# The order in which the sync engine issues the spreads of the k projections and the row maxima

**Profile.** The page is one execution under the profiler, slowest core; times in us unless marked ns, Lnnn a source line. Parts: engine busy times, 40 slices in busy tenths (PEclk is TensorE's granted clock), DMA queues, the critical chain, the costliest instruction groups (busy, mean ns, idle before and its releaser), DMA issues.

```text
span 2451.4 us, 60501 instructions
## 1 busy us (share of the span) xinstructions
PE 2110.8 (86%) x16562; PEld 1476.3 (60%) x16562; DVE 1677.7 (68%) x5864; ACT 1359.9 (55%) x2625; POOL 1329.3 (54%) x2187
## 2 busy tenths in 40 slices
PE   3689888889888899888889888889988889988896
PEld 2346655666666566665666666566666656666665
DVE  5677766777666676766777777677766677667661
ACT  0356555556555566655556555556655556655563
POOL 2345665555565465665555565555565555566453
PEclk6799999999899899999999999999999999999998
DMA  3322333322233232233222333331323322223310
GB/s 87 103 74 70 85 88 95 85 79 66 81 87 95 79 85 62 85 87 94 81 80 65 86 86 97 85 89 57 87 78 97 91 78 70 82 76 95 87 38 27
DMA packets 196073, 197.21 MB, mean 80 GB/s; under 512 B 49818, under 2 KB 170778, under 8 KB 195610
## 3 DMA queue, kind: packets, MB, share of 16 engines
q1 hardware_dynamic: 189524, 175.84, 25.3%
q0 software_dynamic: 6144, 16.79, 2.6%
HBM read 37.85 MB, written 17.83 MB: 23 GB/s over the span
## 4 chain that ended last, share of the span: by engine, by line
PE 65%; SPq 14%; DMA 7%; issue 6%; DVE 4%; POOL 3%; ACT 1%; POOLq 0%; DVEq 0%; ACTq 0%
PE ffn_bank L933 11%; PE pv_bank L865 11%; PE st_bank L824 10%; PE acc_bank L953 10%; SPq L312 9%; PE s_bank L847 9%; PE front_bank L882 3%; PE front_bank L892 3%; DMA q_aug<-m_parts 3%; PE acc_bank L906 3%; DMA inv_denom<-inv_scratch 3%; SPq L339 2%; PE ffn_bank L906 2%; PE front_bank L873 2%; POOL yT L452 1%
## 5 line engine op out<-in xcount | busy, mean ns | idle before, releaser
L581 DVE CUSTOM_DVE_ANT_0 s_bank<-s_bank,mask 128x512 f32<-128x512 f32 (+3 forms) x2048 | 963.6, 510 | 423.7 <-PE s_bank L847 419.5
L508 ACT ACTIVATE prob<-st_bank 128x512 f32<-128x512 f32 x1280 | 729.3, 597 | 411.0 <-PE st_bank L824 409.8
L426 POOL TENSOR_SCALAR_AFFINE_SELECT prob<-prob 128x256 f32<-128x256 f32 (+1 forms) x1280 | 464.5, 372 | 649.8 <-ACT prob L508 641.4
L824 PE MATMUL st_bank<-q_aug,k_aug 112*128 112x128 bf16 (+3 forms) x3584 | 523.5, 252 | 184.8 <-DMA q_aug<-m_parts 150.3
L847 PE MATMUL s_bank<-k_aug,q_aug 102*128 102x512 bf16 (+3 forms) x2048 | 509.5, 311 | 68.3 <-DVE row_max L581 66.6
L824 PEld LDWEIGHTS st_bank<-q_aug,k_aug 112*128 112x128 bf16 (+1 forms) x3584 | 245.0, 100 | 391.5 <-DMA q_aug<-m_parts 159.0
L439 POOL TENSOR_TENSOR h_lo<-h_full,h_hi 128x512 fp32r<-128x512 f32 x256 | 328.5, 1283 | 272.5 <-ACT h_hi L559 271.2
L865 PE MATMUL pv_bank<-prob,v_aug 128*32 128x512 f32 (+3 forms) x4096 | 390.3, 481 | 0.2 <-POOL prob L426 0.2
L555 ACT ACTIVATE h_full<-ffn_bank,b_col 128x256 f32<-128x256 f32 x512 | 214.7, 472 | 181.3 <-PE ffn_bank L933 179.6
L933 PE MATMUL ffn_bank<-x2T_hi,w1T 128*128 128x256 f32 x1024 | 304.9, 327 | 2.7 <-ACT h_full L555 2.6
L581 DVE DVE_READ_ACCUMULATOR2_ANT row_max<- 128x1 f32 x2048 | 282.5, 138 | 0.7
(11 more groups left out here) (111 smaller groups left out, 3025.4 us busy)
## 6 DMA issues: line engine op xcount, KB each, us to landing
q_aug<-parts SPq DMA_DIRECT2D x384, 128.0 KB, 2.4
k_aug<-parts SPq DMA_DIRECT2D x384, 128.0 KB, 2.5
res<-emb SPq DMA_DIRECT2D x32, 512.0 KB, 4.7
yT<-y_raw SPq DMA_DIRECT2D x128, 128.0 KB
inv_denom<-inv_scratch SPq DMA_DIRECT2D x64, 256.0 KB
out<-res SPq DMA_DIRECT2D x32, 512.0 KB, 2.9
q_aug<-m_parts SPq DMA_DIRECT2D x384, 4.0 KB, 1.7
emb<-table,ids POOLq DMA_INDIRECT x128
```

The costliest lines, as they stand in the source:

```text
L426: pool.affine_select(out=v, in_=v, compare_op=ALU.is_ge, fill=0.0, base=0, pattern=pat, channel_multiplier=-1).then_inc(zero_done, 1)
L508: act.activation(prob[:, m, :], st_bank[n % 2][:], ACT.Exp).then_inc(exp_done, 1)
L581: ins = dve.tensor_tensor_reduce(bank_cols, bank_cols, mask[:, T - w:T], 1.0, MASKED, ALU.add, ALU.max, row_max[:, g % 2, GH * h + qb:GH * ...
L824: ins = pe.matmul(st_bank[n % 2][:, col + a - q0:col + z - q0], k_aug[0:rows, par, GH * g + h, q0:q0 + P], q_aug[0:rows, par, GH * g + h, ...
```

**Timings so far.**

| | before |
|---|---|
| median of 3 runs | 2458.22 us (2455.08 to 2464.2) |
| the profiled execution, its own time | 2453.93 us |
| span of its profile | 2451.4 us |
| PE busy | 2110.8 us (86%) |
| DVE (VectorE) busy | 1677.7 us (68%) |
| ACT (ScalarE) busy | 1359.9 us (55%) |
| POOL (GpSimd) busy | 1329.3 us (54%) |
| mean granted TensorE clock | 0.918 of full |
| longest chain, by engine | PE 65%, SP's queue 14%, DMA 7%, issue 6% |
| SP's queue at the spreads (L312), in the chain | 9% |
| DMA `q_aug<-m_parts`, in the chain | 3% |

**Task.**

```python
h = take(L0_tok_weight, x)                     # x: (32, 512) ids, hidden size 256
# attention, 16 heads of 16, ALiBi bias, causal
q, k, v = split(einsum('btc,fc->btf', layernorm(h), W_attn))
scores = q @ k.T / sqrt(16) + slopes * (pos_k - pos_q), -inf above the diagonal
h = h + (softmax(scores) @ v) @ W_proj.T
# feed-forward with ternary weights, 256 -> 1024 -> 256
W1q, W2q = clip(round(W / (mean(abs(W)) + 1e-5)), -1, 1)
h = h + relu(layernorm(h) @ W1q.T + b1) @ W2q.T + b2
```

**Change tried.** The table that gives the slots of SP's four spreads is edited. Spread 1 (k of heads 0 to 7) moves from slot 15 to slot 18, spread 3 (k of heads 8 to 15) from slot 23 to slot 25. In one slot SP handles the spread first, then the maxima (L339), then the copies out of `y_raw`. SP's work in the slots concerned is: slot 12 `y_raw` copies; 13 spread 0; 17 maxima of group 2; 22 spread 2 and `y_raw` copies; 27 maxima of group 3. The slots 23 to 26 hold nothing else for SP.

```diff
--- before.py
+++ after.py
@@ -125,7 +125,7 @@
 INV_SLOT = {27: 0, 6: 1}
 INV_OUT_SLOT = {28: 0, 7: 1}
 NORM_SLOT = {33: 0, 11: 1}
-SPREAD_SLOT = {13: 0, 15: 1, 22: 2, 23: 3}
+SPREAD_SLOT = {13: 0, 18: 1, 22: 2, 25: 3}
 STAT2_LAG, NORM2_LAG = 1, 3
 B2_SLOT = {20: 0, 23: 1}
 OUT_ADD_SLOT = {32: 0, 3: 1}
```

**Outcome.** Change in run time: -7.4%.

| | before | after |
|---|---|---|
| median | 2457.84 us (4 runs, 2455.08 to 2464.2) | 2276.88 us (4 runs, 2273.53 to 2280.2) |
| ratio, 95% interval | | 0.926 [0.9236, 0.9284] |
| span of the profile | 2451.4 us | 2273.0 us |
| PE busy | 2110.8 us | 2045.5 us |
| PE not busy (span less busy) | 340.6 us | 227.5 us |

The kernel became 7.4% faster, 181 us. The span fell by 178.4 us: 113.1 us of it is idle time of TensorE, and 65.3 us is busy time, though TensorE does the same 16562 matmuls.

A forecast was written before the change was run, and what follows sets the result against it. The prediction took the kernel, where the change acts, to be bound by SP's program order, not TensorE. 2458 less 127 (wait for the maxima) less 25 (lower clock) gave 2306 us, range 2262 to 2352.

The forecast's parts named there:

- The idle time: TensorE's wait before slot 20: maxima issued about 1205.8 instead of 1209.96, saving some 4.1 us in 31 iterations, 127 us.
- The clock: Work behind the slot 20 wait runs at the lower clock; part may become faster, 0.8 us an iteration, 25 us.
- The moved spread coming late: Spread 1 lands near 1214; slot 23's plain score unit needs it near 1215.5, a margin of 1.5 us.
- the loss forecast for the other side: Spread 1 misses slot 23 and ScalarE's buffer; 4.1 us return plus 0.5 each iteration: 2474 us; slower by over 0.5%: 0.02.
- The last k projection's spread: Moving spread 3 changes nothing: SP has no other work between slots 23 and 25, so issue order stays.
- Transfers as the cause: Six-small-DMA run's rival: spread 1's transfers held up the maxima's landing or work around them; 2277 to 2310 us, no chance given.

**Why the prediction was right, and where it was off.**

**The main cause.** Once in every iteration, before the first transposed scores of the third head group (slot 20 of 40), TensorE waited for that group's row maxima, three DMAs of 4 KB. SP had issued the k spread first, six DMAs of 128 KB that copy the k projection of heads 0 to 7 into `k_aug` (3.78 us), though the maxima had been cut and ready 1.9 us before that spread began (1203.92 against 1205.83 in one iteration). With the maxima first they go out 0.23 us after the end of the spread before them, in place of 4.37 us, and TensorE's wait for them falls from 150.3 to 25.0 us. With six DMAs of 8 KB put in front of the maxima again, 138 of the 181 us came back (2414.57 us); with half of the spread in front the kernel took 2353.33 us. Beside the 2276.88 us of the change (timed apart from these two, where the kernel before took 2457.84 us and not 2452.6), that is 138 us for 31 times 3.20 us of added delay and 76 us for 31 times 2.11 us; the old order is 181 us for 31 times 4.14 us. Each microsecond of delay, as read in one iteration of each kernel, cost 1.2 to 1.4 us of time.

**The idle time: right.** I forecast 4.1 us in each of 31 iterations, 127 us, from the maxima's issue at the end of spread 0 and a landing as fast as before. The wait fell by 125.3 us. The total idle time of TensorE fell by 113.1 us, 14 less than forecast; 12.2 us came back in other places, 7.8 of them as waits for the moved spread.

**The clock: right in kind, too small in size.** I took 0.8 us an iteration, 25 us, for the work behind the wait that ran at the lower clock. TensorE's busy time fell by 65.3 us, 2.0 us for each of 32 batches, with the number of matmuls unchanged. This term was 40 us too small and the idle time 14 us too large; together they make the miss, 152 us forecast and 2306 us, against 181 measured. That the lower clock comes of the standing still was shown without touching SP: ten useless matmuls in the old wait made the kernel 46 us faster (2406.62 against 2452.6 us) and took 52.6 us off TensorE's other work. In the 15 of 31 iterations where they left at most 2.4 us of the wait, the 16 matmuls of the attention output behind it went from 1.94 to 1.07 us; where 3.3 us or more were left, they mostly stayed slow. The trace of the kernel before had the price: that block was 0.9 us dearer than at the higher clock, and the feed-forward matmuls behind it 1.0 us dearer (2.01 us where like ones later took 0.96). That is 1.9 us in each iteration, some 60 us, and I took less than half of it without a row that said so. The comparison that I did show was not of like with like: 16 attention output matmuls in 1.87 us and 8 later ones in 1.00 us are 0.12 us each in both, because the later ones are wider (512 columns), so that row by itself doesn't show a lower clock. The clock was lower there, but that this row led me to it was luck.

The Trainium skill, "TensorE: Matmul & The Clock Gate", section "Why this matters for your kernels", advises against long idle gaps between bursts of matmuls, as the clock falls in them. The runs here agree, with 52.6 us of busy time for a gap filled in part and 65.3 us for a removed one.

**The moved spread coming late: rightly put aside, but not free.** I gave it a margin of 1.5 us before slot 23, whose plain scores are the first to need it. TensorE waited for it 13 times, 7.8 us in all, at most 1.3 us; the loss forecast for the other side (4.6 us in each iteration) did not come. A part of that rival did occur: ScalarE waited for the k spread's buffer in 28 places, 34.2 us in all and up to 4.3 us, where it had not waited before (it is the last projection's buffer, and not the third's as I wrote). Its wait for the q spread ahead of it grew from 93.5 to 112.8 us. The k spreads' landing now stands in the longest chain with 4%: in those iterations the chain runs through SP's issues of both spreads and the maxima, and then through ScalarE. What that costs in time was not separated.

**The last k projection's spread: no effect, as said.** The diff moves it from slot 23 to 25. Between these SP has nothing else to do, and the order of instructions is the same with or without that edit; it was not timed alone.

**Transfers as the cause: refuted.** If the 768 KB of the spread had held up the maxima's landing, 48 KB in its place would have cost nothing; it cost 138 us. TensorE also went on no sooner after the maxima's issue with 48 KB ahead of them (4.00 us in one iteration) than with 768 KB (3.71 us). The Trainium skill, "DMA: Bandwidth & Descriptors", section "Anatomy of one DMA — SWDGE (gpsimd) path", says that any wait on a semaphore is made by the issuing sequencer and that its dispatch of one DMA is about 50 ns. The first half fits the order found here. The second, which that section gives for GpSimd's path, doesn't carry over to SP: one issue kept SP's queue 600 ns (median) for a spread and 582 ns for the maxima, where six issues would have cost 0.3 us as an estimate from that section's figure. The measurement decides.

**What to carry to other kernels.**

In an engine that issues DMAs in program order, put the small transfer that the bottleneck waits for ahead of the large ones that nobody needs yet: its cost is not its bytes but the issues in front of it, about 0.6 us each here. Read a wait of the bottleneck back to the issue, then to when its data were ready; the gap between the two is what reordering can win. Where TensorE stands still, add what the work behind the wait costs at the lower clock: here 65 us of busy time beside 125 us of wait.

**What the hardware showed that I had not expected.**

- The issue time of a DMA on SP does not follow its bytes: 600 ns (median) for 128 KB out of `parts`, 582 ns for 4 KB out of `m_parts`, 315 ns for 8 KB from the identity matrix to HBM. Whether the target in HBM or the shape makes the last one cheap was not separated.
- One issue now and then takes far longer. In one iteration of the kernel after, the three issues of the maxima took 2.73 us, where 1.82 is usual, and the wait for them 2.87 us; the longest single issue of the maxima was 1.84 us. In the same microseconds GpSimd issues a gather. That one causes the other was not tried; in other iterations such a gather overlaps issues of the maxima of the usual length (1251.87 for 1.09 us, beside 1252.49 for 1.82 us).

The timeline of the kernel after around it:

```profile
1184.75 1.09 POOL L412 DMA_INDIRECT emb<-table,ids  x1 [0.17 <-issue]
...
1185.13 2.73 SPq L339 DMA_DIRECT2D q_aug<-m_parts  x3
...
1189.81 0.40 PE L824 MATMUL st_bank<-q_aug,k_aug 112*128 112x128 bf16 x2 [2.87 <-DMA q_aug<-m_parts]
```

- The useless matmuls in the old wait also shortened the stretches outside slots 15 to 25, by 0.6 us an iteration together (48.91 to 48.27 us in the means): 31 times that is 20 us, beside 30 us from the stretches of slots 15 to 25 (24.40 to 23.42 us). Why the others shortened is open.
